# A streamed graph layer: rings of loaded and rounded tiles resized, two PSUM sets, finishing work spread, engine loops unrolled

## What was changed

All loops are written out. The rings have sizes of their own: 6 `raw`, 3 `hi` and 3 `lo` tiles. `acc` and `aux` become one PSUM tensor of two sets, and group `g` adds into set `g % 2`; the finished group is transposed in its own set while the next one fills the other, so that a group's first step waits for the normalisation of the group two before it. Relu, addition, transposition, statistics, scale and normalisation of a group are put at fixed steps of the next, one piece a step, the whole group's scale at once where it was made in halves. The residual addition moves from GpSimd to VectorE, except for two banks of the last group. The store goes out before step 52 (it was step 44). The small copy in the step of 32 items moves from VectorE to ScalarE, and the last step of a group is no longer rounded bank by bank.

```diff
-SLOTS = 4
...
+RAW_SLOTS, HI_SLOTS, LO_SLOTS = 6, 3, 3
...
+RELU_AT, ADD_AT, TRANSPOSE_AT, STATS_AT, MERGE_AT = 3, 4, 8, 11, 15
+ROOT_AT, SCALE_AT, NORM_AT, STORE_AT = 19, 20, 28, 52
...
-        acc = ctx.enter_context(nc.psum_tensor("acc", [P, BANKS, BANK], F32))
-        aux = ctx.enter_context(nc.psum_tensor("aux", [P, BANKS, BANK], F32))
...
+        acc = ctx.enter_context(nc.psum_tensor("acc", [P, 2, BANKS, BANK], F32))
...
+            def load(g, k):
+                t = g * STEPS + k
+                if k == X_STEP:
+                    source, rows = x_T[g * P:(g + 1) * P, 0:GROUP_USERS], P
+                elif k == TAIL_STEP:
+                    row, rows = g * ITEMS + (ITEMS - TAIL), TAIL
+                    source = adj_T[row:row + rows, 0:GROUP_USERS]
+                else:
+                    row, rows = g * ITEMS + (k if k < TAIL_STEP else k - 2) * P, tile_rows(k)
+                    source = adj_T[row:row + rows, 0:GROUP_USERS]
+                if t >= RAW_SLOTS:
+                    sp.wait_ge(lo_ready, t - RAW_SLOTS + 1)
+                sp.dma_start(raw[0:rows, t % RAW_SLOTS, :], source).then_inc(raw_loaded[t % RAW_SLOTS], 16)
...
+            for g in range(1, GROUPS):
+                for k in range(STEPS):
+                    if k == STORE_AT:
+                        sp.wait_ge(normed, g)
+                        store(g - 1, 0, SUBS)
+                    load(g, k)
...
-            with pool.Fori(1, GROUPS) as g:
-                add_residual(g - 1, banks())
-            add_residual(GROUPS - 1, (banks()[0], banks()[-1]))
...
+            def round_step(g, k):
+                t = g * STEPS + k
+                act.wait_ge(raw_loaded[t % RAW_SLOTS], 16 * (t // RAW_SLOTS + 1))
+                if t >= HI_SLOTS:
+                    act.wait_ge(step_done, t - HI_SLOTS + 1)
+                source, target = raw[:, t % RAW_SLOTS, :], hi[:, t % HI_SLOTS, :]
+                if k == TAIL_STEP:
+                    act.activation(target[2 * TAIL:3 * TAIL, :], source[0:TAIL, :], ACT.Copy)
+                    act.activation(target[0:TAIL, :], source[0:TAIL, :], ACT.Copy).then_inc(hi_ready, 1)
+                    return
+                if k == X_STEP:
+                    act.activation(res[:, :], source, ACT.Copy)
+                rows = tile_rows(k)
+                act.activation(target[0:rows, :], source[0:rows, :], ACT.Copy).then_inc(hi_ready, 1)
...
+            for g in range(1, GROUPS):
                 e = g - 1
-
-                for j in range(LAST_SLOT):
-                    act.wait_ge(step_done, g * COUNTED + (j - SLOTS + 2))
-                    round_tile(g, GROUP_START, j)
-                    if j == 0:
-                        relus(e)
-
-                round_tile(g, GROUP_START, LAST_SLOT)
-                for b in range(1, WOVEN):
-                    for j in range(SLOTS):
-                        if b in MERGE_BLOCKS and j == SLOTS // 2:
-                            take_root(e, MERGE_BLOCKS.index(b))
-                        if b in NORM_BLOCKS and j == 0:
-                            normalise(e, NORM_BLOCKS.index(b))
-                        round_step(g, b, j)
-                with act.Fori(WOVEN, SPECIAL) as b:
-                    for j in range(SLOTS):
-                        round_step(g, b, j)
-                act.wait_ge(out_stored, g * 32)
-                round_special_block(g)
-                round_last_block(g)
-
-            e = GROUPS - 1
-            relus(e)
-            take_root(e, 0)
-            normalise(e, 0, of_banks=range(0, 1))
-            take_root(e, 1)
-            normalise(e, 0, of_banks=range(1, 2))
-            normalise(e, 1, of_banks=range(0, 1))
-
+                for k in range(STEPS):
+                    if k in range(RELU_AT, RELU_AT + BANKS):
+                        take_relu(e, k - RELU_AT)
+                    if k == ROOT_AT:
+                        take_root(e + 1, slice(0, SUBS))
+                    if k == NORM_AT:
+                        act.wait_ge(shift_ready, e + 1)
+                        if e > 0:
+                            act.wait_ge(out_stored, 32 * e)
+                    if k in range(NORM_AT, NORM_AT + SUBS):
+                        done = normalise(e, k - NORM_AT)
+                        if k == NORM_AT + SUBS - 1:
+                            done.then_inc(normed, 1)
+                    round_step(g, k)
...
+            def subtract_step(g, k):
+                t = g * STEPS + k
+                dve.wait_ge(hi_ready, t + 1)
+                source, rounded = raw[:, t % RAW_SLOTS, :], hi[:, t % HI_SLOTS, :]
+                if k == TAIL_STEP:
+                    dve.tensor_tensor(rounded[TAIL:2 * TAIL, :], source[0:TAIL, :],
+                                      rounded[0:TAIL, :].bitcast(F32), ALU.subtract).then_inc(lo_ready, 1)
+                    return
+                if t >= LO_SLOTS:
+                    dve.wait_ge(step_done, t - LO_SLOTS + 1)
+                rows = tile_rows(k)
+                dve.tensor_tensor(lo[0:rows, t % LO_SLOTS, :], source[0:rows, :],
+                                  rounded[0:rows, :].bitcast(F32), ALU.subtract).then_inc(lo_ready, 1)
...
+                for k in range(STEPS):
+                    subtract_step(g, k)
+                    if k in range(ADD_AT, ADD_AT + BANKS):
+                        add_residual(e, k - ADD_AT)
+                    if k in range(STATS_AT, STATS_AT + BANKS):
+                        take_stats(e, k - STATS_AT)
+                    if k in range(MERGE_AT, MERGE_AT + 2):
+                        done = merge_stats(e, k - MERGE_AT)
+                        if k == MERGE_AT + 1:
+                            done.then_inc(merged, 1)
+                    if k in range(SCALE_AT, SCALE_AT + 6):
+                        make_scale(e + 1, slice(0, SUBS), k - SCALE_AT)
...
+            for g in range(1, GROUPS):
+                if g >= 2:
+                    pe.wait_ge(normed, g - 1)
+                for k in range(LAST_STEP):
+                    if k in range(TRANSPOSE_AT, TRANSPOSE_AT + BANKS):
+                        pe.wait_ge(y_ready, (g - 1) * BANKS + k - TRANSPOSE_AT + 1)
+                        transpose_bank(g - 1, k - TRANSPOSE_AT)
                     multiply_step(g, k)
                 multiply_last_step(g)
```

More of the change, by code:

```diff
@@ L40 @@
 WIDTH = [min(BANK, GROUP_USERS - n * BANK) for n in range(BANKS)]
+COLS = [slice(n * BANK, n * BANK + WIDTH[n]) for n in range(BANKS)]
 TAIL = 32
@@ L124, in build @@
         item_loaded = [sem(f"item_loaded{i}") for i in range(2)]
-        raw_loaded = [sem(f"raw_loaded{j}") for j in range(SLOTS)]
+        raw_loaded = [sem(f"raw_loaded{j}") for j in range(RAW_SLOTS)]
         ident_ready = sem("ident_ready")
@@ L156, in build @@
         block = ctx.enter_context(nc.Block())
-        def banks():
-            return [(n, slice(n * BANK, n * BANK + WIDTH[n])) for n in range(BANKS)]
+        LAST = GROUPS - 1
         @block.sync
@@ L200, in store @@
             def store(e, first, end):
                 whole = min(end, SUBS - 1)
-                rows = out[bass.ds(e * GROUP_USERS + first * P, (whole - first) * P), :]
+                rows = out[e * GROUP_USERS + first * P:e * GROUP_USERS + whole * P, :]
                 sp.dma_start(rows.rearrange("(s p) c -> p s c", p=P), norm[:, first:whole, :]
@@ L213, in _ @@
             load_items(0, skip=BATCH)
-            for j in range(1, SLOTS):
-                load(FIRST_GROUP, 0, j)
+            for k in range(1, 4):
+                load(0, k)
             load_items(1)
[L217 to L234, removed]
-            e = GROUPS - 1
+            for k in range(4, STEPS):
+                if k % CHUNK == CHUNK - CHUNK_LEAD and k // CHUNK + 1 in range(2, CHUNKS):
+                    c = k // CHUNK + 1
+                    sp.wait_ge(h_psum_done, 4 * (c - 1))
+                    load_items(c)
+                load(0, k)
@@ L252, in _ @@
                                base=0, pattern=[[-1, P]], channel_multiplier=1).then_inc(ident_ready, 1)
[L254 to L257, removed]
-            with pool.Fori(1, GROUPS) as g:
-                add_residual(g - 1, banks())
-            add_residual(GROUPS - 1, (banks()[0], banks()[-1]))
+            for n in (0, BANKS - 1):
+                pool.wait_ge(relu_done, LAST * BANKS + n + 1)
+                pool.tensor_tensor(res[:, COLS[n]], relu[:, COLS[n]], res[:, COLS[n]], ALU.add
+                                   ).then_inc(y_too_ready, 1)
@@ L295, in round_h @@
+            def round_h(q):
+                tiles = batch_tiles(q)
                 act.wait_ge(h_sum_ready, q + 1)
-                act.activation(h_hi[:, bass.ds(q * BATCH, tiles), :].rearrange("p t c -> p (t c)"),
+                act.activation(h_hi[:, q * BATCH:q * BATCH + tiles, :].rearrange("p t c -> p (t c)"),
                                h_sum[:, 0:tiles * HID], ACT.Copy).then_inc(h_hi_ready, 1)
[L299 to L303, removed]
```

(232 more changed lines are left out.)

215 lines of the change are left out of this document (31 added, 184 removed).

## The computation

```python
h = item_feat @ W_item.T + b_item
b = x @ W_user.T + b_user
y = x + relu(adj @ h + b)
m = mean(y, axis=-1); v = mean((y - m) ** 2, axis=-1)
out = (y - m) / sqrt(v + 1e-5)
```

## Where the time went without the edit

| | |
|---|---|
| median of 3 runs | 1190.15 us (1180.06 to 1193.64) |
| span of the profiled execution | 1175.1 us |
| TensorE busy | 1125.3 us (96%) |
| VectorE busy | 959.1 us (82%) |
| ScalarE busy | 811.5 us (69%) |
| moved by DMA | 416.40 MB, mean 354 GB/s |
| share of the load queue's packets in the time of the 16 DMA engines | 93.2% |

### Profiler output for the unedited kernel

One profiled execution on the slowest core, in us unless ns is written; L12 is line 12 of the kernel. 1 busy time (PEld: TensorE's weight loads), 2 busy tenths in 40 slices (PEclk: granted clock), 3 DMA queues, 4 the chain that ended last, 5 costly groups with the idle time before them and its releaser, 6 DMA issues.

```text
span 1175.1 us, 14913 instructions
## 1 busy us (share of the span) xinstructions
PE 1125.3 (96%) x4998; PEld 920.2 (78%) x4998; DVE 959.1 (82%) x689; ACT 811.5 (69%) x551; POOL 35.1 (3%) x26
## 2 busy tenths in 40 slices
PE   6999999999999999999999999999999799999995
PEld 5888888878877778788778878888777688887784
DVE  5898888978877789887778889888687888877796
ACT  5676666766786677766857786677666766766684
POOL 0000000010000000200000011000000300000000
PEclk9999999999999999999999999999999999999998
DMA  9999999889999999999999999999999999999993
GB/s 358 403 380 394 355 373 345 325 318 361 377 347 349 362 382 362 359 349 353 345 370 380 389 361 338 357 360 359 372 362 346 354 353 354 350 352 373 365 368 114
DMA packets 68481, 416.40 MB, mean 354 GB/s; under 512 B 6752, under 2 KB 17008, under 8 KB 68048
## 3 DMA queue, kind: packets, MB, share of 16 engines
q1 hardware_dynamic: 68080, 415.44, 93.2%
q0 software_dynamic: 64, 0.07, 0.1%
q10 hardware_dynamic: 288, 0.13, 0.0%
HBM read 410.49 MB, written 5.12 MB: 354 GB/s over the span
## 4 chain that ended last, share of the span: by engine, by line
DMA 34%; PE 31%; DVE 15%; ACT 12%; issue 5%; SPq 3%; ACTq 0%; POOL 0%; DVEq 0%; POOLq 0%
DMA raw<-adj_T 33%; PE acc L563 30%; DVE lo L387 13%; ACT hi L268 10%; SPq L207 2%; PE aux L558 1%; ACT stage L316 1%; DVE hi L396 1%; DMA b_user_col<-b_user 1%; SPq L171 1%; DVE stats L431 0%; DVE hi L395 0%; SPq L204 0%; ACT stage L302 0%; DVE res L469 0%
## 5 line engine op out<-in xcount | busy, mean ns | idle before, releaser
L387 DVE TENSOR_TENSOR lo<-raw,hi 128x2000 fp32r<-128x2000 f32 x390 | 876.3, 2257 | 194.5 <-ACT hi L268 191.8
L268 ACT ACTIVATE hi<-raw 128x2000 fp32r<-128x2000 f32 (+1 forms) x395 | 738.7, 1878 | 329.8 <-DMA raw<-adj_T 280.6
L563 PE MATMUL acc<-hi,h_hi 128*128 128x512 f32 (+1 forms) x1580 | 432.0, 392 | 19.7 <-issue 9.1
L563 PE MATMUL acc<-lo,h_hi 128*128 128x512 f32 (+1 forms) x1580 | 431.0, 391 | 5.8 <-DVE lo L387 5.6
L563 PE MATMUL acc<-hi,h_lo 128*128 128x512 f32 (+1 forms) x1580 | 428.2, 389 | 0.0
L563 PEld LDWEIGHTS acc<-hi,h_hi 128*128 128x128 f32 x1580 | 294.5, 189 | 86.7 <-ACT hi L268 15.8
L563 PEld LDWEIGHTS acc<-lo,h_hi 128*128 128x128 f32 x1580 | 295.1, 188 | 77.1 <-DVE lo L387 17.9
L563 PEld LDWEIGHTS acc<-hi,h_lo 128*128 128x128 f32 x1580 | 297.4, 188 | 61.5
L257 POOL TENSOR_TENSOR res<-stage,res 128x512 f32<-128x512 f32 (+1 forms) x18 | 33.2, 1880 | 1125.8 <-ACT stage L302 1125.8
L558 PE MATMUL aux<-w_item,stage 128*128 128x128 f32 x158 | 23.5, 298 | 8.8 <-DMA w_user<-w_user_T 5.8
L558 PEld LDWEIGHTS aux<-w_item,stage 128*128 128x128 f32 x158 | 22.8, 212 | 10.2 <-DMA w_user<-w_user_T 5.8
(11 more groups left out here) (29 smaller groups left out, 52.2 us busy)
## 6 DMA issues: line engine op xcount, KB each, us to landing
raw<-adj_T SPq DMA_DIRECT2D x385, 1000.0 KB, 6.9
raw<-x_T SPq DMA_DIRECT2D x5, 1000.0 KB, 4.8
raw<-adj_T SPq DMA_DIRECT2D x5, 875.0 KB, 5.9
out<-stage SPq DMA_DIRECT2D x4, 960.0 KB, 8.2
stage<-item_T SPq DMA_DIRECT2D x3, 1024.0 KB, 8.7
raw<-adj_T SPq DMA_DIRECT2D x5, 250.0 KB, 4.5
stage<-item_T SPq DMA_DIRECT2D x1, 960.0 KB, 8.8
stage<-item_T SPq DMA_DIRECT2D x1, 768.0 KB, 9.1
```

The lines of the kernel that those rows point to most:

```text
L268: act.activation(hi[0:rows, j, :], raw[0:rows, j, :], ACT.Copy).then_inc(hi_ready, 1)
L387: dve.tensor_tensor(lo[0:rows, j, :], raw[0:rows, j, :], hi[0:rows, j, :].bitcast(F32), ALU.subtract).then_inc(lo_ready, 1)
L563: return pe.matmul(acc[:, n, 0:WIDTH[n]], weights, moving[0:rows, j, n * BANK:n * BANK + WIDTH[n]], start=start, stop=stop)
```

## A guess before measuring

The prediction took the adjacency stream on saturated DMA as the bound: 416 MB at 369 to 384 GB/s plus about 25 us gave a span near 1,132 us. With about 13 us for timed runs it forecast 1,146 us, from 1,110 to 1,180.

## Measured

The edit saved 3.6% of the run time.

The median fell from 1190.37 us (1180.06 to 1193.64, four runs beside it) to 1144.29 us (1144.16 to 1144.48): a ratio of 0.9644, 95% interval 0.9578 to 0.9709; the medians lie 46 us apart. The profiled execution took 1144.19 us and its span is 1142.4 us.

The account below looks back on a forecast made before the run.

Parts of the forecast that it names:

- The ring is full and the stream still starves the engines: Ring of four loaded tiles: issuing queue spent 766.9 us waiting for a subtraction, ScalarE 280.6 us waiting for loads.
- The sum of 11.0 us a turn, 2.76 us a tile: Loaded-tile slot: landing 6.9 us, rounding 1.88 us, subtraction 2.26 us; 11.0 us for four slots without queueing.
- I expect the transfers to become saturated: Adjacency stream: six slots put more loads in flight; 369 to 384 GB/s, so 1,128 to 1,084 us for 416 MB.
- The 416 MB of the sum: Adjacency stream: taken as 416 MB streamed once, needing 1,084 us at 384 GB/s or 1,128 us at 369 GB/s.
- A span of 1,132 us in the middle and timed runs 13 us above it: Whole kernel: span 1,110 to 1,153 us, including about 25 us for start and closing work; timed runs about 13 us above.
- Group starts, four times 5 us: Dip at group starts, 16 us at 256 GB/s: closing it saves 5 us, four times, already inside the span sum.
- The addition on VectorE: Residual addition moved to VectorE: costs it some 11 us over the kernel, off the path.
- rings of three: Rounded and remainder rings: leave TensorE two steps behind-buffered, about 5 us, more than rounding plus subtraction at 1.88 plus 2.26 us.
- The other side: Rival: more loads only stretch each transfer, smaller rings tie ScalarE to TensorE; about 1,200 us; chance of slower 0.07.

## Review

### Why the prediction was right, and where two of its terms were not

The main cause is the two more slots for loaded tiles: with that ring alone put back from six tiles to four the changed kernel took 1168.03 us (1161.11 to 1175.07) in place of 1144.29 us. A slot's turn is one load, one rounding (1.88 us), one subtraction (2.25 us) and the next issue. With four slots and the median load of 6.9 us a turn is about 11.2 us, an estimate; turns that follow each other in the chain of the kernel before took 9.71 to 11.75 us. TensorE needs 10.9 us for the four steps that it does meanwhile, 2.72 us for each step's twelve matmuls, and waits when a turn is longer; with six slots a turn may take 16.3 us. With all three rings put back to four tiles the changed kernel took 1173.06 us; and with the finishing work in its old places, a change of the rings alone from 4, 4, 4 to 6, 3, 3 took the time from 1185.62 to 1148.02 us. A ring of five loaded tiles was not tried, nor one of six beside larger rings of rounded tiles.

- *"The ring is full and the stream still starves the engines"*: right. With four loaded tiles and a third of the matmuls left out the kernel still took 1166.74 us, 6.3 us less than with all of them; a lighter TensorE doesn't turn a slot faster. It held for the last four of the five groups, which fell from 227 to 230 us each to 219.7 us; in the first, TensorE led before the change too, and its last step began at 243.8 us before and at 245.5 us after. The sum of 11.0 us a turn, 2.76 us a tile, had no comparison with TensorE's 2.72 us beside it, which decides what more slots can bring.
- *"I expect the transfers to become saturated", with 369 to 384 GB/s as the ceiling*: this step failed. It took a DMA share of 96 to 98% for a full pipe. With six slots and a third of the matmuls left out the same transfers ran at 397 GB/s over the span, with a load-queue share of 98.3%; a stretch of 16 us in the changed kernel reached 425 GB/s, and 40 us of the kernel before, which had four slots, 409 GB/s. Nor did six slots put more loads under way, as the step supposed: the mean number was 2.3 before and after. The new limit is TensorE: 93% of the chain that ended last, 2.72 us a step, 200 us without a gap. That the number came out all the same is partly luck: the best of the rows used, 384 GB/s with TensorE busy for 40 of 40 us, was near TensorE's own pace, a tile of 1.024 MB in 2.72 us or 376 GB/s, an estimate. (The 416 MB of the sum are all that the DMA moves; 400 MB of them are adjacency.)
- *A span of 1,132 us in the middle and timed runs 13 us above it*: two errors that cancelled. The span is 1142.4 us, 10 us longer, and the device time 1144.19 us, only 1.8 us more; in a later run of the kernel before the two also lie 1.8 us apart (1189.41 and 1187.6 us). The 13 us set the span of one quick execution, 1175.1 us, against other, slower ones: their mean lies 12.9 us above it and their median 15.05 us. The kernel before scatters, from 1177.23 to 1191.13 us in twelve of 13 later runs and 1196.73 us in one. A span should be compared with the time of the same execution. The last addition is also off by one: 1,132 and 13 are 1,145 us, where 1,146 us was forecast.
- *Group starts, four times 5 us, to be closed by the two PSUM sets and the spread finishing work*: right in kind with four slots, small with six. Putting the finishing work in its old places on top of rings of four cost 12.6 us (1173.06 to 1185.62 us), but with rings of six only 3.7 us (1144.29 to 1148.02 us). The two parts of the change buy partly the same thing. The likely reason, which no run isolates, is that tiles landed in the six slots carry TensorE over a group's start, however the work there is arranged.
- *The addition on VectorE, rings of three*: off the path, as said. The 18 additions on VectorE took 12.6 us, where some 11 us had been estimated. ScalarE does wait 284.6 us for TensorE to free a rounded slot, and that costs nothing, since TensorE has its next tile.
- *The other side ("more loads only stretch each transfer")*: did not come. A load landed in 5.9 us, by the median, where it had taken 6.9 us. Why it landed sooner stays open: with the finishing work put back and six slots TensorE leads as well, and a load took 6.8 us. Stretching shows only where TensorE is light: 10.3 us, and even so the rate over the span was the highest of all, 397 GB/s.
- Loops: with rings and finishing work put back and only the written-out loops and small moves left, the kernel took 1185.62 us, a ratio to the kernel before of 1.0005 (0.9964 to 1.0047).

The Trainium skill, "Perfetto Trace Analysis", section "Identifying the Most-Contended Engine", says to judge DMA by HBM utilization and not by occupancy, which sixteen engines make misleading. These traces agree: the load queue's share was 93.2% at 354 GB/s in the kernel before and 98.3% at 397 GB/s with the lighter TensorE, so the share rose by a twentieth and the rate by an eighth. The Trainium skill, "DMA: Bandwidth & Descriptors", section "Measured", gives 425 GB/s for one load of 16 MB on a single core, issued from GpSimd; the same 425 GB/s stands in the changed kernel's 16 us around a group's start, with loads of 1 MB issued from SyncE.

### What to carry to other kernels

Before a busy share is called a limit, follow one buffer through the chain. Add up its own load, the work of those who read it and the next issue, without any wait for another engine, and divide by the number of slots. If that is more than a step of the slowest engine, the number of slots is the limit, whatever the engines' shares say; if it is less, that engine's step is. Take the load's time from a trace, and expect it to grow where more loads really are under way: 10.3 us here with 3.9 of them, 6.9 us with 2.4.

The extra slots for the loaded tiles were worth more here than the tidier finishing work (37.6 against 12.6 us, each alone), and they made that work almost worthless (3.7 us); so try two such parts apart. The memory for the extra slots came from the rings behind them: with four loaded tiles, shrinking both from four to three cost nothing that could be measured, and with six loaded tiles and rings of three TensorE had no gap in 200 us.

### Not expected

Which engine leads can be seen in the scatter of these runs. The two kernels that TensorE leads repeat within about half a microsecond (1144.16 to 1144.48 us and 1147.80 to 1148.33 us, four runs each). Those in whose chain loads come first or close to it scatter by 6 to 17 us (1169.53 to 1175.82, 1159.34 to 1168.24, 1041.96 to 1049.49 and, in ten runs, 1177.09 to 1193.81 us). The kernel with four loaded tiles and smaller rings behind them, led by TensorE in its quick run, took 1161.11 to 1175.07 us. Why the loads' own pace varies from run to run was not tried.

Over all 400 tile loads of a trace, from issue to landing, the mean number under way was 2.3 in the kernel before, 2.3 in the changed kernel, 2.4 with four slots and the lighter TensorE, and 3.9 with six slots and the lighter TensorE. So the changed kernel is faster than the one before with no more loads under way. Its extra slots hold tiles that have landed: a tile waited 6.1 us on average from landing to its rounding, where it had waited 0.3 us.
